# Order of VectorE's and ScalarE's work in the expert blocks of layers 0 and 3, and the place of a value projection

## What was changed

- At the front of both blocks, VectorE makes the hidden products, their low parts and layer 0's ranks ahead of the weights' next low part; ScalarE makes each unit's high part right after its silu and one weight piece, and copies layer 1's second keys after that. The new functions `product` and `hidden_high` note what is made already, so that the loop skips it. In layer 3 the products of units 3 and 4 go ahead of the sigmoid and of the gates.
- Layer 0: the first of the two value projections for layer 1 moves from behind `down(5)` to ahead of `down(0)`, into the bank `psY[3]`; ScalarE copies it in the loop at unit 2.
- Layer 3: the 8 clock-keeping matmuls ahead of `down(0)` go away.
- Layer 3's end: the high part of unit 15 goes ahead of the last silu, the low parts of units 15 and 16 go from VectorE to GpSimd, and the last down product takes the pass with the hidden low part last and waits for it only there.

```diff
--- before.py
+++ after.py
@@ -2319,7 +2319,7 @@
 
     LAG = 1
 
-    POOL_LOWS = {"L0": range(3, 8), "L1": range(8), "L3": [2, 3, 12, 13, 14]}[name]
+    POOL_LOWS = {"L0": range(3, 8), "L1": range(8), "L3": [2, 3, 12, 13, 14, 15, 16]}[name]
     soon = name in ("L0", "L3")
     following = NextAttention(c, after) if after else None
     late = range(inp.ready, B)
@@ -2359,7 +2359,7 @@
         s_hh, s_hl = S("hidden_high"), S("hidden_low")
         s_wm, s_wmc = S("w_means_made"), S("w_means_copied")
         wmeans = psGU[2][:].rearrange("p b d -> p (b d)")
-        vbanks = psGU[0:B] if kn else psY[2:2 + B]
+        vbanks = [psY[3], psGU[1]] if kn else psY[2:2 + B]
 
         def unit_w(ww, u, a, m):
 
@@ -2463,8 +2463,19 @@
                 def down(u):
 
                     wait(pe, s_hh, (u + 1) * NCH)
+                    passes = ((hh, c.wh), (hl, c.wh), (hh, c.wl))
+                    if shared and u == U - 1:
+                        wait(pe, s_x, (u - 3) * B)
+                        for k, (a, b) in enumerate((passes[0], passes[2], passes[1])):
+                            if k == 2:
+                                wait(pe, s_hl, (u + 1) * NCH)
+                            for t in range(B):
+                                last = nc.tensor.matmul(psY[u % 4][:, t, :], a[u % SETS][0][:, t * P:(t + 1) * P],
+                                                        down_w(b, u, 0), start=k == 0 and t == 0, stop=k == 2,
+                                                        skip_group_check=True)
+                        last.then_inc(s_y, 1)
+                        return
                     wait(pe, s_hl, (u + 1) * NCH)
-                    passes = ((hh, c.wh), (hl, c.wh), (hh, c.wl))
 
                     def one(e, t, part, a, b, first, end):
 
@@ -2504,13 +2515,15 @@
                     if early_kv and u == 2 // EX:
 
                         pe.wait_ge(following.s_kc if kn else following.s_vc, B)
-                    if shared and u == 0:
-                        c.pe_keep_clock(psY[3][:].rearrange("p b d -> p (b d)"), 8)
+                    if kn and u == 0:
+                        pe.wait_ge(following.s_kc, B)
+                        following.pe_V(pe, vbanks[0], 0)
+                    if kn and u == 3:
+                        pe.wait_ge(following.s_vc, 1)
                     down(u)
                     if kn and u == U - 3:
-                        for b in range(B):
-                            pe.wait_ge(s_h, U - GU + b + 1)
-                            following.pe_V(pe, vbanks[b], b)
+                        pe.wait_ge(s_h, U - GU + 2)
+                        following.pe_V(pe, vbanks[1], 1)
                     if kn and u == U - 2:
                         pe.wait_ge(s_h, U - 1)
                         for i, m in enumerate(("L2", "L3")):
@@ -2544,22 +2557,32 @@
                     ins.then_inc(s_ch, 1)
                     dve.wait_ge(s_ch, n)
 
+                product_made, low_made = set(), set()
+
                 def low(m):
 
                     u, ch = divmod(m, NCH)
-                    if m >= 0 and u not in POOL_LOWS:
+                    if m >= 0 and m not in low_made and u not in POOL_LOWS:
+                        low_made.add(m)
                         wait(dve, s_hh, m + 1)
                         hidden_low(dve, v, u, ch)
 
+                def product(m):
+
+                    if m in product_made:
+                        return
+                    product_made.add(m)
+                    i, rows = m % NB, chunks[m % NCH][1]
+                    wait(dve, s_u, m + 1)
+                    wait(dve, s_sg, m + 1)
+                    wait(dve, s_hl, m - NB + 1)
+                    v.tensor_tensor(hf[i][0:rows, :], sg[i][0:rows, :], psGU[m % GU][0:rows, 1, :], ALU.mult).then_inc(s_h, 1)
+
                 def hidden(u):
 
                     for ch in range(NCH):
                         m = u * NCH + ch
-                        i, rows = m % NB, chunks[ch][1]
-                        wait(dve, s_u, m + 1)
-                        wait(dve, s_sg, m + 1)
-                        wait(dve, s_hl, m - NB + 1)
-                        v.tensor_tensor(hf[i][0:rows, :], sg[i][0:rows, :], psGU[m % GU][0:rows, 1, :], ALU.mult).then_inc(s_h, 1)
+                        product(m)
                         low(m - 1)
                         if NCH > 1 and u >= 2 and u + 1 < U:
                             ring.low(dve, v, (u + 1) * PU + ch)
@@ -2649,32 +2672,33 @@
                     v.tensor_scalar(tmp[:], lg[:], -1.0, None, ALU.mult).then_inc(s_d, 1)
                 if not soon and rt:
                     rt.dve_reduce(dve)
-                for u in range(LOOK):
-                    low_next()
-                    hidden(u)
-                    if soon and u == 0:
-                        if not shared:
-                            ranks(lg)
-                        if rt:
-                            rt.dve_reduce(dve)
-                if rt:
-                    rt.dve_fill(dve)
+                product(0)
+                if not shared:
+                    ranks(lg)
+                low(0)
+                product(1)
+                low_next()
+                low(1)
                 if kn:
                     kn.dve_means(dve)
-                if shared:
-                    sigmoid()
-                elif name == "L1":
-                    softmax()
 
                 added = 0
                 for u in range(U):
-                    low_next()
+                    if not (shared and u == 0):
+                        low_next()
                     if u + LOOK < U:
                         hidden(u + LOOK)
-                    if soon and shared and u == 0:
+                    if shared and u == 0:
+                        low_next()
+                        product(3)
+                        sigmoid()
                         ranks(key)
+                    if shared and u == 1:
+                        product(4)
                     if u == LAG:
                         gates()
+                    if shared and u == 1:
+                        low(4)
                     if cq and u == 3:
                         cq.dve_heads(dve)
                     if kn and u == 4:
@@ -2753,21 +2777,27 @@
                 elif not soon:
                     act.wait_ge(s_d, 1)
                     nc.scalar.activation(key[:], tmp[:], ACT.Exp).then_inc(s_e, 1)
+                high_made = set()
+
                 def silu_one(u, ch):
 
                     m, rows = u * NCH + ch, chunks[ch][1]
 
                     wait(act, s_u, m + 1)
                     wait(act, s_h, m - NB + 1)
+                    if m == U * NCH - 1:
+                        hidden_high(m - 1)
                     nc.scalar.activation(sg[m % NB][0:rows, :], psGU[m % GU][0:rows, 0, :], ACT.Silu).then_inc(s_sg, 1)
-                    hidden_high(m - 1)
+                    if m > LOOK:
+                        hidden_high(m - 1)
                     if m == U * NCH - 1:
                         hidden_high(m)
 
                 def hidden_high(m):
 
-                    if m < 0:
+                    if m in high_made:
                         return
+                    high_made.add(m)
                     u, ch = divmod(m, NCH)
                     rows = chunks[ch][1]
                     wait(act, s_h, m + 1)
@@ -2775,12 +2805,11 @@
                     nc.scalar.copy(hh[u % SETS][ch][0:rows, :], hf[m % NB][0:rows, :]).then_inc(s_hh, 1)
 
                 for u in range(LOOK):
-                    for ch in range(NCH):
-                        silu_one(u, ch)
-                        if early_kv and u == ch == 0:
-                            high_next()
-                            following.act_K(act, psY[3], 1)
+                    silu_one(u, 0)
                     high_next()
+                    hidden_high(u)
+                if early_kv:
+                    following.act_K(act, psY[3], 1)
                 if rt:
                     rt.act_functions(act)
                 if early_kv and not kn:
@@ -2801,6 +2830,8 @@
                             silu_one(u + LOOK, ch)
                         if ch == 0:
                             high_next()
+                        if kn and u == 2:
+                            following.act_V(act, vbanks[0], 0)
                         if kn and u == 4:
                             kn.act_squares(act)
                         for j in itertools.islice(new, 1):
@@ -2809,8 +2840,7 @@
                     nc.scalar.preload_act_table_set("natural_log_exp_and_others")
                 if kn:
                     kn.act_rstd(act)
-                    for b in range(B):
-                        following.act_V(act, vbanks[b], b)
+                    following.act_V(act, vbanks[1], 1)
                     act.wait_ge(s_wm, 1)
                     nc.scalar.copy(c.w_means[:, 1:, :].rearrange("p i n -> p (i n)"), wmeans).then_inc(s_wmc, 1)
 
```

## The program it belongs to

```python
# layer 0 (cut)
logits = xf @ router_w.T
topk_vals, topk_idx = jax.lax.top_k(logits, TOP_K)           # TOP_K = 2
topk_weights = jax.nn.softmax(topk_vals, axis=-1)
gate = jax.nn.silu(jnp.einsum('nd,edf->enf', xf, w1))
value = jnp.einsum('nd,edf->enf', xf, w2)
expert_out = jnp.einsum('enf,efd->end', gate * value, w3)
out = jnp.sum(expert_out[topk_idx, tok] * topk_weights[..., None], axis=1)

# layer 3 (cut)
scores = jax.nn.sigmoid(x @ gate_w.T)
_, topk_idx = lax.top_k(scores + expert_bias[None, :], TOP_K)  # TOP_K = 4
topk_w = jnp.take_along_axis(scores, topk_idx, axis=-1)
topk_w = topk_w / jnp.sum(topk_w, axis=-1, keepdims=True)
out = sum over experts e of combine[:, e] * (silu(x @ wg[e].T) * (x @ wu[e].T)) @ wd[e].T
out = out + shared                                             # the same form, weight 1

# layer 1's attention needs, from the context alone
k = ctx @ Wk + bk ;  v = ctx @ Wv + bv
```

## The kernel as it stood

| what | value |
|---|---|
| time, median of 3 runs | 356.08 us (340.09, 356.08, 356.15) |
| the profiled execution's own time | 338.91 us |
| its span on the slowest core (core 2) | 337.0 us; the eight cores 335.4 to 337.0 us |
| TensorE busy, share of the span | 306.3 us, 91% |
| VectorE busy | 251.7 us, 75% |
| ScalarE busy | 174.9 us, 52% |
| GpSimd busy | 173.1 us, 51% |
| layer 0's expert block, 97 to 109 us | TensorE 11.35 us, VectorE 11.83 us busy |
| layer 3's expert block, 302 to 330 us | TensorE 28.00 us, VectorE 25.36 us, GpSimd 18.52 us busy |
| its end, 330 to 337 us | TensorE 2.61 us, VectorE 4.47 us, GpSimd 0.00 us busy |

### One profiled run, no edit

How to read it: one execution, slowest core, us unless ns; L and a number is a source line. 1 busy time by engine, 2 the same in 40 slices (tenths; PEclk the granted TensorE clock), 3 DMA queues, 4 the chain that set the end, 5 groups by cost and what they waited for, 6 DMA issues and landing times. The chain is left out here.

```text
span 337.0 us, 7039 instructions; the slowest of 8 cores (335.4 to 337.0 us)
## 1 busy us (share of the span) xinstructions
PE 306.3 (91%) x2428; PEld 244.7 (73%) x2446; DVE 251.7 (75%) x557; ACT 174.9 (52%) x385; POOL 173.1 (51%) x178
## 2 busy tenths in 40 slices
PE   8996899989989987979999999889888899889994
PEld 3665699986779656758899998456664666579994
DVE  4578888893699589886579873676778777379976
ACT  3565577653464566725676653145441374446631
POOL 1299706280362477312243895979535740167840
PEclk9999999999999999999999999999999999999999
DMA  7878601666000075008533100750000000460000
GB/s 178 269 237 201 168 2 49 233 127 163 2 2 1 0 217 221 3 0 259 195 140 143 50 0 2 222 201 2 4 0 2 2 2 0 147 230 2 1 2 31
DMA packets 12380, 31.25 MB, mean 93 GB/s; under 512 B 4149, under 2 KB 7993, under 8 KB 10426
## 3 DMA queue, kind: packets, MB, share of 16 engines
q1 hardware_dynamic: 12058, 29.37, 28.5%
q0 software_dynamic: 288, 1.44, 1.5%
HBM read 30.54 MB, written 0.26 MB: 91 GB/s over the span
## 5 line engine op out<-in xcount | busy, mean ns | idle before, releaser
L129 DVE TENSOR_TENSOR moe_wl<-moe_raw,moe_wh 128x768 fp32r<-128x768 f32 x37 | 37.1, 1009 | 6.9 <-ACT moe_wh L121 6.9
L121 ACT CAST moe_wh<-moe_raw 128x768 fp32r<-128x768 f32 x45 | 37.3, 834 | 0.0
L1526 ACT ACTIVATE L_pT<-L_psE 128x1024 f32<-128x1024 f32 x20 | 20.5, 1024 | 27.7 <-PE L_psE L1490 27.7
L3072 POOL TENSOR_TENSOR L1moe_hl<-L1moe_hf,L1moe_hh 128x256 fp32r<-128x256 f32 x22 | 20.0, 922 | 25.1 <-ACT L1moe_hh L3112 22.5
L1505 DVE TENSOR_REDUCE L_mxp<-L_psS 128x8 f32<-128x1024 f32 (+2 forms) x24 | 24.7, 1041 | 6.0 <-PE L_psS L1481 5.8
L545 POOL TENSOR_TENSOR moe_wl<-moe_raw,moe_wh 128x1024 fp32r<-128x1024 f32 x9 | 22.3, 2473 | 9.4 <-ACT moe_wh L535 8.8
L535 POOL CAST moe_wh<-moe_raw 128x1024 fp32r<-128x1024 f32 x9 | 10.7, 1193 | 19.8 <-PE l_psY L702 19.8
L129 POOL TENSOR_TENSOR moe_wl<-moe_raw,moe_wh 128x768 fp32r<-128x768 f32 x10 | 18.5, 1846 | 2.8 <-DVE L3moe_hl L2396 2.5
L2911 PE MATMUL L1moe_psGU<-L1in_xh,moe_wh 128*128 128x256 f32 x88 | 18.1, 287 | 0.8 <-issue 0.5
L2997 DVE TENSOR_TENSOR L1moe_hf<-L1moe_sg,L1moe_psGU 128x256 f32<-128x256 f32 x22 | 9.1, 420 | 11.7 <-PE L1moe_psGU L2911 7.1
L2911 PE MATMUL L1moe_psGU<-L1in_xh,moe_wl 128*128 128x256 f32 x88 | 17.6, 281 | 0.0
(11 more groups left out here) (495 smaller groups left out, 1054.2 us busy)
## 6 DMA issues: line engine op xcount, KB each, us to landing
moe_raw<-in_L_pack SPq DMA_DIRECT2D x14, 1152.0 KB, 8.6
moe_raw<-in_L_attn SPq DMA_DIRECT2D x12, 512.0 KB, 7.5
moe_raw<-in_L_pack SPq DMA_DIRECT2D x2, 768.0 KB, 5.4
L1moe_spread<-in_c_gate_spread POOLq DMA_DIRECT2D x1, 1152.0 KB, 11.3
moe_raw<-in_L_pack SPq DMA_DIRECT2D x1, 384.0 KB, 3.1
x<-in_x SPq DMA_DIRECT2D x1, 256.0 KB, 3.1
w_L1q<-in_L_xattn_Wq SPq DMA_DIRECT2D x1, 256.0 KB
w_L1d<-in_L_xattn_Wkv_dca SPq DMA_DIRECT2D x1, 256.0 KB
```

Source lines behind the costliest of these rows:

```text
L121: copy(self.c.wh[:, s], self.c.raw[:, s]).then_inc(self.s_hi, 1)
L129: ops.tensor_tensor(self.c.wl[:, s], self.c.raw[:, s], self.c.wh[:, s].bitcast(F32), ALU.subtract).then_inc(self.s_lo, 1)
L1526: nc.scalar.activation(pT[m % 2][:], psE[:], ACT.Exp, scale=SCALE).then_inc(s_ex, 1)
L3072: nc.gpsimd.tensor_tensor(hl[u % SETS][:], hf[u % HF][:], hh[u % SETS][:].bitcast(F32), ALU.subtract).then_inc(s_hl, 1)
```

## On the chip

The kernel now needs 0.6% less time.

The changed kernel takes 337.21 us (median of 15 runs), the kernel before 338.94 us (15 runs). The ratio is 0.994 with a 95% interval of 0.9925 to 0.9956: 2.0 us faster, between 1.5 and 2.5 us. One run after and two before lie on a higher level (350.45, 356.08 and 356.15 us); the ratio is formed without them.

A forecast was written before the change was run, and what follows sets the result against it. TensorE was taken to set the pace in both expert blocks, so only its waits could be won: 1.3 + 1.6 + 1.0 = 3.9 us, from 340.1 us to 336.2 us, range 333.5 to 353 us.

The forecast's parts named there:

- layer 0: Layer 0's block: the first value projection (1.58 us) fills TensorE's 1.36 us hole before the first down product; gain about 1.3 us.
- layer 3's front: Layer 3 before the first down product: it starts 2.6 us earlier, a stall takes back 1.0 us, leaving 1.6 us.
- a stall at unit 5: Layer 3, down product of unit 5: VectorE reaches additions and low part late, stalling TensorE an estimated 1.0 us, not repeated.
- the gates would not move with TensorE: Layer 3's front: GpSimd's power still ends at 300.16 us, so ranks and gates behind it on VectorE cannot start earlier.
- a slack of 0.3 us per unit: Layer 3: VectorE has about 0.3 us to spare per unit, so the stall at unit 5 does not recur.
- GpSimd's power of 5.4 us: Layer 3's front: the power, still ending at 300.16 us, holds the ranks and gates behind it on VectorE.
- Layer 3's end: End of layer 3's block: VectorE's two low parts (0.98 us) go to GpSimd, last additions start earlier; gain 1.0 us.
- A gain under 2%: Whole kernel: forecast 1.2% faster; a change within 2% either way was given chance 0.89.
- a gain of 2%: Whole kernel: faster by over 2% needs 6.8 us, more than all the waits seen; chance 0.07.

## Looking back

### Why the forecast's direction held, its size did not, and which of its steps failed

**The main cause of the 2.0 us is layer 0's block.** It became 2.15 us shorter (28.00 to 25.85 us), and with the new order in layer 0 alone the kernel took 0.9914 of the time before (0.9889 to 0.9939). With the new order in layer 3 alone it took 1.0011 (0.9994 to 1.0027). The forecast was 3.9 us: 1.3 from layer 0, 1.6 from layer 3's front, 1.0 from its end. So the direction was right and the size twice too large.

**Two errors hid each other, which was luck.** Layer 0 gave 0.85 us more than forecast, layer 3 at least 2.2 us less. The forecast's time, 336.2 us against 337.21 us measured, looks closer than its gain because it started from 340.1 us, while the median before is 338.94 us. Its range, 333.5 to 353 us, is ten times as wide as the gain.

**Layer 0: the mechanism was right, the size too small.** The forecast had a value projection of 1.58 us fill a hole of 1.36 us and run over it by 0.2 us. It took 1.58 us and ran over by 0.06 us: the first down product starts 8.50 us after the block's first matmul, 8.44 us before. On core 4, which took 28.0 us before as most cores did, the sixth down product starts at 19.70 us in place of 20.16 us, 0.46 us earlier, and the way from it to the seventh, where one of two projections is gone, takes 2.28 us in place of 3.98 us, 1.70 us less (the projection's 1.58 us and 0.12 us more). Together that is 2.16 us. The 0.46 us are a term that the sum lacked. Before, TensorE waited 0.42 us ahead of the third down product for a low part on VectorE, which came late behind a weight piece and took 1.18 us beside a GpSimd subtraction of 2.00 us. After, it comes when GpSimd is done and takes 0.42 us; a smaller wait of 0.23 us comes one unit later. The order of the work and the place of the projection were not run apart: this split is read from the traces.

**Layer 3's front: this step failed.** The forecast was that the first down product would start 2.6 us earlier, that 1.0 us would come back in a stall at unit 5 (the sixth down product), and that 1.6 us would stay. It did start 2.70 us earlier, but TensorE then waited 1.92 us ahead of the fifth down product and 0.33 us ahead of the sixth, where 0.15 us of the gain was left. The fifth needs the bank that the first addition frees, and the addition needs the gates. That the gates would not move with TensorE was right: they began 8.43 us after the block's first gate matmul in both kernels. What the forecast took for granted was that they would last as long as before: from the sigmoid's first step to the gates' end they took 6.0 us in place of 4.8 us, and the first addition came 1.55 us later than before, counted from the same matmul. The forecast also gave VectorE a slack of 0.3 us per unit; TensorE's 28.00 us less VectorE's 25.36 us of busy time, over some 13 units, is 0.2 us.

**What made the gates longer is VectorE blocked by GpSimd.** The forecast named GpSimd's power of 5.4 us at their head as what holds them. With the power replaced by a copy, layer 3's block stayed at 42.1 to 42.2 us on the cores whose clock did not fall, and TensorE waited 1.87 us in the same place. Before, GpSimd's power ran until just ahead of the gates, and its next subtraction fell beside a VectorE reduction (0.69 us). The new order put two GpSimd subtractions of hidden values and one of weights beside the gates, and three steps that take 0.18 to 0.19 us alone took 0.71, 0.73 and 0.98 us, each ending as a subtraction did: 1.9 us in all. With nothing on GpSimd there, and VectorE's instructions and their order unchanged, the gates took 4.14 in place of 6.00 us, the wait of 1.92 us went, and the block took 40.5 us in place of 42.2 us. This agrees with the Trainium skill, "SBUF — State Buffer", section "Who interferes with whom": a VectorE instruction with two SBUF inputs contends with a GpSimd instruction that reads SBUF, one in a mode that uses both port pairs contends with GpSimd too, whoever is first has the shared pair for the whole instruction and the other is fully blocked, and tensor_reduce does not contend. The reduction's 0.69 us with a GpSimd subtraction beside it and 0.69 us with GpSimd idle show the last point here; no run shows whether the two steps that are tensor_scalar were in such a mode. One thing differs from that rule, and the measurement decides: GpSimd's power reads two SBUF tiles for 5.4 us, and beside it VectorE's subtractions of two SBUF tiles took 0.95 to 0.96 us (128x768) and 0.42 us (128x256), as they do with GpSimd idle.

**A cost that the forecast didn't have: the clock.** TensorE had been kept busy by 8 matmuls on zeros in the front's hole; these went, and the new wait was left empty. Right after it the granted clock was 0.50 (1.2 of 2.4 GHz) for some 3 us on part of the cores: 52 of 112 core executions have a mean clock under 0.9965, against 3 of 152 before. In the profiled execution such cores took 42.6 to 42.7 us for layer 3's block, against 42.1 to 42.2 us, so they lost all that the new order had won there. With 8 matmuls on zeros put into the wait, 1 of 48 had such a mean, and all cores of the profiled execution took 42.1 to 42.2 us. The slowest of eight cores sets the time, and in 12 of 14 executions of the changed kernel it was one with such a clock. So this is a likely reason why layer 3's part gave nothing, but what it costs in the end's time was not resolved (0.9935, 0.991 to 0.9961, with the wait filled; 0.994 without). With the new order in layer 3 alone there was a second one: on two of eight profiled cores a step of 0.18 us took 1.84 us beside the GpSimd subtraction of the weights, and the block took 43.1 and 43.6 us, on the first of them at full clock.

**Layer 3's end: the direction held, the size didn't.** The forecast was 1.0 us from moving two low parts to GpSimd and making the values' high part of unit 15 early; it took both low parts, 0.98 us, for what TensorE waits for. But only the first of them stood ahead of the down product that waited, the second ended 0.46 us behind its start. The high part still stands behind ScalarE's wait for the last gate matmul and came 0.28 us earlier, and GpSimd's low part took 0.73 us in place of 0.49 us on VectorE. TensorE still waited 0.63 us (0.66 us before). Of the block's 0.40 us, 0.03 us were in hand at the last but one down product, and 0.37 us came behind it. Rounding those values ahead of that wait was not tried.

**The chances.** A gain under 2% was the likeliest, and 0.6% came. All of TensorE's waits in the two blocks that the profile shows, the filled part included, were about 5 us, less than the 6.8 us that a gain of 2% needs.

### What to carry to other kernels

When a wait is taken out of a pipeline, look at which instructions of VectorE and GpSimd will now run side by side: a chain of small VectorE steps is the worst place for a long GpSimd subtraction, as each step can be held until it ends, and which step is held can differ from core to core. Follow an early start to the first buffer that has to come free, and compute when that happens in the new order, instead of taking the old moment. And when matmuls on zeros are removed, look at the granted clock right after every wait that is left, on all cores.

### What the runs showed of the hardware that was not expected

- A VectorE step on 128x32 numbers took 0.98 us beside a GpSimd subtraction of 1.86 us, and 0.18 us alone; both were tensor_scalar. Later in the same block, from 308 us on, six of VectorE's low parts (128x256) took 1.10 to 1.18 us, each begun beside a GpSimd subtraction of 1.84 to 1.85 us, where they take 0.42 us alone: part of the time that the profile calls busy is waiting.
- GpSimd's power held VectorE up at no place in 5.4 us, though GpSimd's subtractions do. So a busy GpSimd is not enough: which instruction it runs counts.
- After a wait of 1.9 us on TensorE, in a stretch where it was otherwise almost fully busy, the granted clock fell to 0.50 on part of the cores (three of eight in the profiled execution, 52 of 112 core executions by the mean clock); with eight matmuls on zeros in the wait it fell there on none of the profiled ones.
